# Causal masks moved off TensorE in two attentions, and the quantised feed-forward as one program

### What is the reference?

```python
# kind a (kind b adds lambda * tanh(Q) J tanh(K) to the scores)
scores = einsum('bqhd,bkhd->bhqk', q, k) * d ** (-0.5)
scores = where(j > i, -inf, scores)
attn = softmax(scores, axis=-1)
ctx = einsum('bhqk,bkhd->bqhd', attn, v)
...
# quantised feed-forward: w = q / 7.5 - 1, times a scale for each group of 16, plus lora_b @ lora_a
h = x
for blk in range(3):
    y = qlora_linear(h, 2 * blk)
    y = (y - mean(y)) * rsqrt(var(y) + 1e-5) * gamma[blk] + beta[blk]
    y = gelu(y)
    h = qlora_linear(y, 2 * blk + 1) + h
```

### What does the change do?

1. Narrow attentions: no mask products. In the maxima of a diagonal tile VectorE adds a mask row and takes the maximum in one instruction for each head, in place of one reduction for two heads. In the scores nothing is masked; after the exponential GpSimd sets the future part of the first 128 columns to zero for all four heads, and the apply product waits for that. In kind a the build writes its high part into the destination itself.
2. Quantised feed-forward: one program for all three blocks. The first weights of each block are centred over the output features once, and its bias too, so that the product comes out with zero mean and the mean product and the subtraction fall away. The order on each engine is written out by hand, and the first product of the next block waits only for its chunk.

```diff
+                def clear_future(n):
+
+                    pool.wait_ge(exped.sem, exped.base + 2 * (n + 1))
+                    at = pr[:, n % PRING, :, :, 0:P].rearrange("p a b m -> p (a b) m")
+                    nc.gpsimd.affine_select(out=at, in_=at, compare_op=ALU.is_ge, fill=0.0, base=0,
+                                            pattern=[[0, LANES], [1, P]], channel_multiplier=-1).then_inc(cleared.sem, 1)
...
+                    for n in s_now:
+                        if masked_step(n):
+                            clear_future(n)
...
-                    masked = t >= CH * c
                     operands = [(main["k"], main["q"])] if kind == "a" else [(pure["k"], pure["q"]), (main["k"], main["q"])]
                     for x, (kt, qt) in enumerate(operands):
                         for i, l in enumerate((2 * p, 2 * p + 1)):
                             mm = nc.tensor.matmul(out[:, i, 0:m], kt[rows(l), b, keys], qt[rows(l), b, queries],
-                                                  start=(x == 0), stop=(not masked and x == len(operands) - 1),
+                                                  start=(x == 0), stop=(x == len(operands) - 1),
                                                   tile_position=(LANE * l, 0))
-                    if masked:
-                        for i in range(2):
-                            mm = nc.tensor.matmul(out[:, i, 0:P], w["identb"][:, :], w["mask_kq"][:, :], start=False,
-                                                  stop=True)
                     mm.then_inc(scored.sem, 1)
 
                 def maxima(n, x):
...
-                    masked = kc == c
                     for i, l in enumerate((2 * p, 2 * p + 1)):
                         mm = nc.tensor.matmul(out[:, i, 0:m], source["q"][rows(l), b, tile * P:(tile + 1) * P],
-                                              source["k"][rows(l), b, kc * BANK:kc * BANK + m], start=True,
-                                              stop=not masked, tile_position=(LANE * l, 0))
-                    if masked:
-                        for i in range(2):
-                            mm = nc.tensor.matmul(out[:, i, m - P:m], w["identb"][:, :], w["mask_qk"][:, :], start=False,
-                                                  stop=True)
+                                              source["k"][rows(l), b, kc * BANK:kc * BANK + m], start=True, stop=True,
+                                              tile_position=(LANE * l, 0))
...
+                        if masked_step(n):
+                            pe.wait_ge(cleared.sem, cleared.base + len([m for m in range(n + 1) if masked_step(m)]))
...
-                    nc.vector.tensor_reduce(pmax[:, u % 2, 2 * p:2 * p + 2, tile - CH * c, kc], pair(("m", 2 * n + x))[:, :, 0:m],
-                                            AX.X, ALU.max).then_inc(max_out.sem, 1)
+                    if kc < c:
+                        nc.vector.tensor_reduce(pmax[:, u % 2, 2 * p:2 * p + 2, tile - CH * c, kc],
+                                                pair(("m", 2 * n + x))[:, :, 0:m], AX.X, ALU.max).then_inc(max_out.sem, 2)
+                        return
+                    for i, l in enumerate((2 * p, 2 * p + 1)):
+                        nc.vector.tensor_tensor_reduce(pair(("m", 2 * n + x))[:, i, 0:m], pair(("m", 2 * n + x))[:, i, 0:m],
+                                                       w["mask_row"][:, BANK - m:BANK], 1.0, LOWEST, ALU.add, ALU.max,
+                                                       pmax[:, u % 2, l, tile - CH * c, kc:kc + 1]).then_inc(max_out.sem, 1)
...
+                nc.tensor.matmul(ps[:, QL, 0:QL], w["mean"][:, :], bias, start=True, stop=True)
...
-                nc.vector.tensor_tensor(w["g_w"][:, :, :], sc[:, :, :], ps[:, 0:QL, 0:E], ALU.add)
+                nc.vector.tensor_tensor(w["g_cb"][:, :], firsts, ps[:, QL, 0:QL:2], ALU.subtract)
+                nc.vector.tensor_tensor(w["g_w"][:, :, :], sc[:, :, :], ps[:, 0:QL, 0:E], ALU.add).then_inc(whole.sem, 1)
+                dve.wait_ge(whole.sem, whole.base + 1)
+                nc.vector.tensor_reduce(total[:, :], w["g_w"][:, 0:QL:2, :], AX.X, ALU.add).then_inc(averaged.sem, 1)
+                dve.wait_ge(averaged.sem, averaged.base + 1)
+                nc.vector.tensor_scalar(total[:, :], total[:, :], 1.0 / E, None, ALU.mult).then_inc(averaged.sem, 1)
+                dve.wait_ge(averaged.sem, averaged.base + 2)
+                for b in range(NB):
+                    nc.vector.tensor_scalar(w["g_w"][:, 2 * b, :], w["g_w"][:, 2 * b, :], total[:, b:b + 1], None,
+                                            ALU.subtract)
     got.passed(16 * n_loads)
-    for s in (ranked, valued, times):
...
+        def tiles(c):
+            return slice(c * CH, (c + 1) * CH)
+
+        with nc.Block() as block:
+            @block.tensor
+            def _(pe):
+                def first_product(b, c):
+                    if b:
+                        pe.wait_ge(added.sem, added.base + CH * (b - 1) + c + 1)
+                    nc.tensor.matmul(ps[:, c, :], w["g_w"][:, 2 * b, :], XN[:, chunk(c)], start=True,
+                                     stop=True).then_inc(first.sem, 1)
+
+                def variance(b, c):
+                    pe.wait_ge(squared.sem, squared.base + CH * b + c + 1)
+                    for t in range(CH * c, CH * (c + 1)):
+                        mm = nc.tensor.matmul(ps[:, CH + c, t:t + 1], sq[:, t * P:(t + 1) * P], w["mean"][:, 0:1],
+                                              start=True, stop=True)
+                    mm.then_inc(var_in.sem, 1)
+
+                def spread_roots(b, c):
+                    pe.wait_ge(inverted.sem, inverted.base + 3 * (CH * b + c + 1))
+                    pe.wait_ge(evac.sem, evac.base + CH * b + c + 1)
+                    for t in range(CH * c, CH * (c + 1)):
+                        at = slice((t % CH) * P, (t % CH + 1) * P)
+                        nc.tensor.matmul(ps[:, c, at], rh[:, t:t + 1].broadcast_to([P, P]), w["identh"][:, :],
+                                         start=True, stop=False)
+                        mm = nc.tensor.matmul(ps[:, c, at], rl[:, t:t + 1].broadcast_to([P, P]), w["identh"][:, :],
+                                              start=False, stop=True)
+                    mm.then_inc(spread.sem, 1)
+
+                def second_product(b, c):
+                    pe.wait_ge(gelued.sem, gelued.base + CH * b + c + 1)
+                    nc.tensor.matmul(ps[:, CH + c, :], w["g_w"][:, 2 * b + 1, :], g[:, chunk(c)], start=True,
+                                     stop=True).then_inc(second.sem, 1)
+
+                for b in range(NB):
+                    first_product(b, 0)
+                    first_product(b, 1)
+                    first_product(b, 2)
+                    variance(b, 0)
+                    first_product(b, 3)
+                    variance(b, 1)
+                    variance(b, 2)
+                    spread_roots(b, 0)
+                    variance(b, 3)
+                    spread_roots(b, 1)
+                    spread_roots(b, 2)
+                    second_product(b, 0)
+                    spread_roots(b, 3)
+                    second_product(b, 1)
+                    second_product(b, 2)
+                    second_product(b, 3)
+
+            @block.scalar
+            def _(act):
+                def square(b, c):
+                    act.wait_ge(evac.sem, evac.base + CH * b + c + 1)
+                    nc.scalar.activation(sq[:, chunk(c)], y[:, chunk(c)], ACT.Square).then_inc(squared.sem, 1)
+
+                def root(b, c):
+                    act.wait_ge(var_in.sem, var_in.base + CH * b + c + 1)
+                    nc.scalar.activation(sd[:, tiles(c)], ps[:, CH + c, tiles(c)], ACT.Sqrt,
+                                         bias=w["eps"][:, 0:1]).then_inc(rooted.sem, 1)
+
+                def gelu(b, c):
+                    act.wait_ge(scaled.sem, scaled.base + CH * b + c + 1)
+                    nc.scalar.activation(g[:, chunk(c)], y[:, chunk(c)], ACT.Gelu, scale=col(f"g_gamma{b}"),
+                                         bias=col(f"g_beta{b}")).then_inc(gelued.sem, 1)
+
+                for b in range(NB):
+                    nc.scalar.activation(spare[:, :], w["eps"][:, 0:1], ACT.Sqrt)
+                    square(b, 0)
+                    square(b, 1)
+                    square(b, 2)
+                    root(b, 0)
+                    square(b, 3)
+                    root(b, 1)
+                    root(b, 2)
+                    root(b, 3)
+                    nc.scalar.activation(spare[:, :], w["eps"][:, 0:1], ACT.Gelu)
                     for c in range(CH):
-                        nc.tensor.matmul(ps[:, c, :], w["g_w"][:, 2 * blk, :], XN[:, chunk(c)], start=True,
-                                         stop=True).then_inc(first.sem, 1)
-
-                @block.scalar
-                def _(act):
+                        gelu(b, c)
```

(142 more changed lines are left out.)

24 lines of the change are left out of this document (9 added, 15 removed).

### What did one profiled run look like?

The page is one execution under the profiler, slowest core; times in us unless marked ns, Lnnn a source line. Parts: engine busy times, 40 slices in busy tenths (PEclk is TensorE's granted clock), DMA queues, the critical chain, the costliest instruction groups (busy, mean ns, idle before and its releaser), DMA issues. The chain is left out here.

```text
span 3703.1 us, 47288 instructions
## 1 busy us (share of the span) xinstructions
PE 3326.8 (90%) x18478; PEld 1154.1 (31%) x18478; DVE 2373.8 (64%) x2977; ACT 2089.5 (56%) x2743; POOL 1481.6 (40%) x1018
## 2 busy tenths in 40 slices
PE   6889989888999998788888786999999999999987
PEld 3223323432333234111111153333333333333324
DVE  3766672246566623799999845766666666666624
ACT  2456565234654653799999742545455555555544
POOL 3534510022212000000000002888888888888880
PEclk7779988778998988555555576999999999999998
DMA  2000000000000000221212001000000010000000
GB/s 94 24 24 24 13 1 1 0 1 1 1 1 1 1 1 34 20 19 13 19 13 19 1 1 29 15 15 15 15 15 15 17 27 15 15 15 15 15 1 12
DMA packets 52511, 53.64 MB, mean 14 GB/s; under 512 B 41473, under 2 KB 42625, under 8 KB 51778
## 3 DMA queue, kind: packets, MB, share of 16 engines
q1 hardware_dynamic: 49698, 41.18, 6.2%
q0 software_dynamic: 2592, 9.44, 0.8%
HBM read 25.44 MB, written 4.19 MB: 8 GB/s over the span
## 5 line engine op out<-in xcount | busy, mean ns | idle before, releaser
L1621 POOL TENSOR_TENSOR wi_acc<-wi_acc,wi_pr 128x1024 f32<-128x1024 f32 x448 | 1054.3, 2353 | 148.4 <-ACT wi_pr L1815 99.8
L829 DVE TENSOR_REDUCE na_pmax<-ps 128x2 f32<-128x1024 f32 (+3 forms) x640 | 671.6, 1063 | 443.5 <-PE ps L658 222.1
L1815 ACT ACTIVATE wi_pr<-ps,d_undo 128x1024 f32<-128x1024 f32 x512 | 562.3, 1113 | 591.1 <-PE ps L1651 554.3
L1870 DVE TENSOR_REDUCE wi_pmax<-ps 128x1 f32<-128x512 f32 x1024 | 658.8, 686 | 353.1 <-PE ps L1693 352.3
L787 ACT ACTIVATE na_pr<-ps,n_undo 128x1024 f32<-128x1024 f32 (+3 forms) x640 | 617.1, 986 | 394.0 <-PE ps L639 231.2
L1194 PE MATMUL ps<-di_qs,di_ks 72*128 72x512 bf16 x1024 | 528.6, 620 | 85.8 <-ACT ps L1222 28.2
L1205 DVE TENSOR_REDUCE di_m_head<-ps 128x1 f32<-128x1024 f32 x512 | 580.6, 1211 | 15.2 <-PE ps L1194 15.2
L1222 ACT ACTIVATE ps<-ps,di_m_head 128x1024 f32<-128x1024 f32 x512 | 557.1, 1091 | 21.6 <-DVE di_m_head L1205 21.5
L1665 PE MATMUL ps<-wi_pr,wi_v 128*64 128x512 f32 x2048 | 494.4, 603 | 1.2 <-ACT wi_pr L1815 1.2
L683 PE MATMUL ps<-na_pr,na_vs 128*32 128x256 f32 (+1 forms) x4608 | 379.2, 416 | 10.9 <-ACT na_us L779 10.2
L1648 PE MATMUL ps<-wi_qq,wi_kk 128*128 128x512 f16 x1024 | 309.9, 384 | 6.8 <-ACT wi_pr L1815 5.9
(11 more groups left out here) (324 smaller groups left out, 3531.5 us busy)
## 6 DMA issues: line engine op xcount, KB each, us to landing
wi_qq<-wi_high SPq DMA_DIRECT2D x32, 256.0 KB, 4.3
bf_tu<-f_up POOLq DMA_DIRECT2D x9, 512.0 KB, 4.6
bf_td<-f_down POOLq DMA_DIRECT2D x9, 512.0 KB, 5.1
di_qs<-dq_parts SPq DMA_DIRECT2D x144, 32.0 KB
di_ks<-dk_parts SPq DMA_DIRECT2D x144, 32.0 KB
wi_kh<-wi_high SPq DMA_DIRECT2D x16, 256.0 KB, 3.1
wi_kk<-wi_high SPq DMA_DIRECT2D x16, 256.0 KB, 4.8
wi_kk<-wi_low SPq DMA_DIRECT2D x16, 256.0 KB, 4.7
```

What stands on the lines that cost most here:

```text
L829: nc.vector.tensor_reduce(pmax[:, u % 2, 2 * p:2 * p + 2, tile - CH * c, kc], pair(("m", 2 * n + x))[:, :, 0:m], AX.X, ALU.max).then_inc(m ...
L1621: nc.gpsimd.tensor_tensor(part, so_far, pr[:, n % RING, :], ALU.add).then_inc(summed.sem, 2 if t == 1 else 1)
L1815: nc.scalar.activation(pr[:, n % RING, :], ps[:, slot(n):slot(n) + 2, :].rearrange("p a b -> p (a b)"), ACT.Exp, scale=w["d_undo"][:, inde ...
L1870: nc.vector.tensor_reduce(pmax[:, 2 * j + n:2 * j + n + 1], bank(e + n), AX.X, ALU.max).then_inc(took_v.sem, 1)
```

### How long did it take before?

| what | us |
|---|---|
| median of 3 runs | 3704.88 (3703.17 to 3711.6) |
| the profiled execution | 3704.84, span 3703.1 |
| TensorE busy | 3326.8 (90%) |
| VectorE busy | 2373.8 (64%) |
| ScalarE busy | 2089.5 (56%) |
| GpSimd busy | 1481.6 (40%) |

### What was expected?

TensorE was taken to set the pace in the attentions, busy 520.52 of 572 us. From 3705 us, 84 (attentions) and 65 (feed-forward) were subtracted and 3 (centring) added: 3559 us; predicted 3560 us, range 3490 to 3625.

### Did it help?

New time over old: 1.0112, so slower.

The changed kernel takes 3747.56 us (median of 4 runs, 3742.57 to 3755.48) against 3705.86 us before. The ratio is 1.0112, with a 95% interval of 1.0088 to 1.0137: it is slower. The prediction said 3560 us.

A forecast was written before the change was run, and what follows sets the result against it.

The forecast's parts named there:

- 84 us from the attentions: Narrow attentions: 169 us from removing 512 mask pairs, less 85 us charged for what comes back, leaving 84 us gained.
- 65 us from the feed-forward: Quantised feed-forward: six blocks of 24.3 us would each need 13.5 us, 65 us gained.
- 3 us for the centring: Quantised feed-forward: centring the weights was to cost about 3 us, once.
- mostly hidden: Narrow attentions: 128 GpSimd selects between exponential and apply product, one slot later, were to be covered by next-slot products.
- this exception: Narrow attentions: the select is not hidden where builds and butterfly passes are ahead of it; no separate size.
- the held ring: Narrow attentions: a ring slot comes free later by the fused maxima's extra 0.16 us; included in the 85 us charge.
- The price of the select: GpSimd in the narrow attentions: each select of 128x512 estimated at 0.7 to 1.2 us from its passes of that size.
- Mask products: TensorE in the narrow attentions: two products hold the engine 0.33 us, so removing 512 pairs gains 169 us.
- Fused maxima: VectorE in the narrow attentions: two passes at 692 ns against one at 1222 ns, 41 us for 256 pairs.
- the term for a block: Quantised feed-forward: one block was to need 13.5 us instead of 24.3 us.
- my chain: Feed-forward block from timeline durations: products and takes 4 us, squares and variances 3, roots 1, table and gelus 4, last 1.5.
- The strongest way to the other side: Attentions: fused reductions hold the ring (210 us), every select is exposed (154 us), ending at 3840 us; slower had chance 0.04.

### Why was the prediction wrong?

The main cause of the outcome: in the attentions the select on GpSimd was put between the exponential and the product that applies it, and TensorE stands still for it. Taking the select and its wait away brought the kernel from 3747.6 to 3601.2 us, 146 us. With all work for masks left out, 128 selects as long on a tile that nobody waits for cost 5 us (3591.7 to 3596.8 us), which is within the noise. So it is TensorE's wait, and not GpSimd's time nor what the selects hold up behind them on GpSimd. And it is twice what taking all 1,024 mask products away from TensorE was worth, 72 us.

Point by point, against the sum of the prediction (84 us from the attentions, 65 us from the feed-forward, 3 us for the centring, 3559 us). Of the 189 us between this sum and the measured time, 97 come from the mask products, 71 from the select and the fused maxima, 17 from the feed-forward and 4 from the kernel before, which took 3709 us beside these runs. With either of the first two alone the kernel would have come out faster than before (3651 or 3677 us), but still above the stated range, which ended at 3625 us.

- The select lies "with products of the next slot between, so it is mostly hidden". This step failed, and without its 146 us the kernel would have been faster than before. TensorE waited for a select 77 times, 98.4 us in all, in two ways. In 53 of these waits (33 us) the select started right behind its exponential and the products between gave too little cover. The next slot (one turn of the plan, which holds a score step, a maxima step and the apply step of the slot before) brings a maxima product first, and that writes into the ring of three bank pairs at the place that the same exponential frees; so it starts with the select and not before it. In one such step the exponential ends at 1100.01, the maxima product runs from 1100.07 for 0.34 us, the select from 1100.08 for 0.63, and the apply product starts at 1100.86. In the other 24 (65 us) the select came late, directly behind another pass of GpSimd, in 17 of them (56.5 us) a build, that is the preparation of an operand. The prediction had named this exception, builds and butterfly passes ahead of the select, and gave it no price of its own. I charged 85 us for the select, the fused maxima and the held ring together; the select alone took 146, and the fused maxima 10 (3591.7 to 3601.2 us). When the apply product alone was issued later in its slot, with no instruction added or removed, the time fell from 3747.6 to 3709.0 us. The waits of the first kind fell to 6 us and those of the second only to 41. That issuing the select ahead of the builds would win these back is not shown.
- The price of the select, 0.7 to 1.2 us, was too high: it took 0.636 us. What a select costs is 146/128 = 1.14 us on average, more than its own length: some come late, as told above, and TensorE's clock was lower as well. Between the kernels with and without the select, TensorE's idle time in the attentions differs by 88 us and its busy time, for the same products, by 51 us, at a mean granted clock of 0.75 and 0.79 with the select against 0.79 and 0.85 without. The prediction had no term for that. The Trainium skill ("TensorE: Matmul & The Clock Gate", section "What's actually happening") says that the gate between 1.2 and 2.4 GHz is set by how busy the array has lately been; the trace of the two kernels agrees in direction, the one with more stalls being at the lower mean clock. With mask products added back beside the select the clock stayed at 0.74 and 0.78 and the time rose to 3803.2 us, although TensorE's idle share in the attentions fell from 21 to 17%. So it takes more than added work to lift it, and what sets it here stays open.
- Mask products: 0.33 us for a pair of them, 169 us for 512 pairs. This term failed too, and it is the largest part of the miss. With all work for masks left out, the kernel went from 3663.9 to 3591.7 us: 72 us, 0.14 us a pair. At 1010.76 us, at a granted clock of 1.00, a pair held the engine 0.22 us; 512 of them make 113 us, and TensorE's busy time fell by 120 us. But 48 us of it came back as idle time, above all before the maxima products, whose weight loads waited 161.5 us for exponentials and not 115.0.
- Fused maxima: 0.16 us more for a masked pair was forecast, 41 us of VectorE's time for 256 pairs. VectorE was busy 764.0 us in the attentions with them and 723.4 without, 41 us more. I had left out the read-out of the result, but it overlaps the next instruction: a head of 512 columns follows the one before after 0.65 us, and the pair lasts 1.43 us and not 1.22. It cost 10 us of the kernel's time, as VectorE had room. This part of the reasoning held.
- Feed-forward: 65 us less 3 for the centring were forecast, 45 us measured (3708.97 to 3663.9 us with this part alone). The mechanism was right, and the term for a block was too low: 13.5 us were forecast, and the last feed-forward shows 19.4 and 14.3. In the first block the first squares start 1.7 us apart, where TensorE's granted clock was 0.74, and 0.86 us apart in the later ones, at 1.00. And the order written by hand puts the second product of chunk 0, which waits for the gelu and its table load, ahead of the last spread of the roots (the products that bring the inverse deviations to all features), so that the last gelu waits 2.33 us for its chunk in the first and third block and 0.97 us in the second; my chain had neither.

The measured parts in one line: 3709 - 45 (feed-forward) - 72 (mask products) + 10 (fused maxima) + 146 (select) = 3748 us. Each part is the difference of two neighbouring runs between the kernel before and the changed kernel, so they must add up; the sum is no test of its own.

The strongest way to the other side had every select exposed at 1.2 us (154 us), beside fused reductions that hold the ring (210 us; its own figures, 256 pairs at 0.8 us, make 205), and slower than before got a chance of 0.04. The first half came out, at 1.14 us for a select on average; the second did not, with 10 us. That it was slower all the same comes from the masks, which were worth less than half of what they were priced at.

### What carries over to other kernels?

Before work moves from the bottleneck engine to an idle one, ask where it lands in the chain between two instructions of the bottleneck. A step between producer and consumer is hidden only by work that could start before the producer ended; where that work waits for the same producer through a shared ring, its length is all the cover there is. And an idle engine that works in order is not free at the moment when it is needed: look at what its program has ahead of the new step, and what those passes wait for. A step of the same length on a scratch tile, without its consumer's wait, tells occupation from latency. And the price of small products on a busy engine is not their length times their number; part of it comes back as waits for the engine that is next in the loop.

### What did the runs show of the hardware?

- A select of 128x512 elements on GpSimd took 0.636 us in 32-bit numbers and 0.639 us in 16-bit numbers.
- The fused add-and-maximum on VectorE, with a 16-bit mask row as second operand, took 316, 449, 582 and 718 ns for 128, 256, 384 and 512 columns out of PSUM, and the read-out of its result 0.142 us; the next one started together with the read-out, 0.65 us after the one before at 512 columns.
- The same TensorE work in the attentions was busy 1039.9 us at a mean granted clock of 0.79 and 0.85, and 1090.7 us at 0.75 and 0.79 with the select and its wait. With 512 products added to the latter the clocks were 0.74 and 0.78.
